# One list of stages for all engines, replaced by a list for each engine

## The edit

The text of the one list is replaced by four, one for each engine; `schedule` takes the engine as a second argument. The banks of the ring are given out by PE's list, and the counts that PE waits for come from the lists of ACT and DVE. In ACT's list, `norm` stands ahead of `probs` of the next pass where it stood behind them. In PE's list, the four `qturn` of a pass no longer stand together. On POOL, `x1_bias` and the first five `split_unit` get stages of their own (`bias`, `splits`): `bias 0` stands between the two key stages, and the splits at the end. Some stages of the start of the experts of batch 1 are also moved. The branch for many keys has the order it had.

```diff
-FEW_KEYS_ORDER = """
-keys 0 0, turn x1T 0, keys 0 1, query 0, kturn 0 0, qstack 0, kv 1 2, kv 1 3, kturn 0 1,
-qturn 0 0, qturn 0 1, qturn 0 2, qturn 0 3, maxima 0 0, maxima 0 1, q 1, maxima 0 2, sum 1, maxima 0 3, linear 1,
-context 1 0, csplit 1 0, qturn2 0 0, qturn2 0 1, turn aoT 1, qturn2 0 2, qturn2 0 3, attended 1,
-probs 0 0 0, qstack 1, keys 1 0, qturn 1 0, qturn 1 1, qturn 1 2, qturn 1 3, maxima 1 0,
-probs 0 0 1, values 0 0 0, maxima 1 1, kturn 1 0, qturn2 1 0,
-probs 0 1 0, turn x1T 1, values 0 0 1, maxima 1 2, keys 1 1, qturn2 1 1,
-probs 0 1 1, values 0 1 0, maxima 1 3, qturn2 1 2, kturn 1 1, query 1, qstack 2, norm 0 0, values 0 1 1,
-qturn2 1 3, qturn 2 0, qturn 2 1, qturn 2 2, qturn 2 3,
-probs 1 0 0, maxima 2 0, norm 0 1,
-probs 1 0 1, values 1 0 0, maxima 2 1, qturn2 2 0,
-probs 1 1 0, values 1 0 1, maxima 2 2, qturn2 2 1,
-probs 1 1 1, values 1 1 0, maxima 2 3, qturn2 2 2, qstack 3, norm 1 0, values 1 1 1, qturn2 2 3,
-qturn 3 0, qturn 3 1, qturn 3 2, qturn 3 3,
-probs 2 0 0, maxima 3 0, norm 1 1,
-probs 2 0 1, maxima 3 1, values 2 0 0, qturn2 3 0, turn oxT 0,
-probs 2 1 0, maxima 3 2, values 2 0 1, qturn2 3 1,
-probs 2 1 1, maxima 3 3, values 2 1 0, project 0, qturn2 3 2, settle 0, norm 2 0, values 2 1 1,
-qturn2 3 3,
-probs 3 0 0, norm 2 1,
-probs 3 0 1, values 3 0 0, turn x2T 0,
-probs 3 1 0, values 3 0 1, route 0, shares 0, experts 1,
-probs 3 1 1, values 3 1 0, experts 2, norm 3 0, values 3 1 1, norm 3 1, experts 3, turn oxT 1,
-experts 2, project 1, experts 3, settle 1, experts 5, turn x2T 1, experts 2, route 1, experts 4,
-shares 1"""
+PE_ORDER = """
+keys 0 0, keys 0 1, turn x1T 0, query 0, kturn 0 0, kv 1 2, kv 1 3, kturn 0 1, qturn 0 0, qturn 0 1, qturn 0 2,
+qturn 0 3, maxima 0 0, maxima 0 1, q 1, sum 1, maxima 0 2, maxima 0 3, linear 1, context 1 0, qturn2 0 0, qturn2 0 1,
+turn aoT 1, qturn2 0 2, qturn2 0 3, attended 1, probs 0 0 0, keys 1 0, values 0 0 0, qturn 1 0, qturn 1 1, qturn 1 2,
+qturn 1 3, maxima 1 0, probs 0 0 1, maxima 1 1, kturn 1 0, probs 0 1 0, qturn2 1 0, turn x1T 1, values 0 0 1,
+maxima 1 2, keys 1 1, qturn2 1 1, probs 0 1 1, values 0 1 0, qturn2 1 2, maxima 1 3, kturn 1 1, query 1, norm 0 0,
+values 0 1 1, qturn2 1 3, qturn 2 0, qturn 2 1, qturn 2 2, probs 1 0 0, maxima 2 0, norm 0 1, probs 1 0 1,
+values 1 0 0, maxima 2 1, qturn2 2 0, qturn 2 3, values 1 0 1, probs 1 1 0, maxima 2 2, qturn2 2 1, probs 1 1 1,
+values 1 1 0, maxima 2 3, qturn2 2 2, qturn 3 0, values 1 1 1, norm 1 0, qturn2 2 3, qturn 3 1, qturn 3 2,
+probs 2 0 0, maxima 3 0, probs 2 0 1, norm 1 1, qturn2 3 0, qturn 3 3, maxima 3 1, values 2 0 0, turn oxT 0,
+probs 2 1 0, values 2 0 1, qturn2 3 1, maxima 3 2, values 2 1 0, probs 2 1 1, maxima 3 3, qturn2 3 2, project 0,
+qturn2 3 3, norm 2 0, probs 3 0 0, values 2 1 1, probs 3 0 1, values 3 0 0, norm 2 1, turn x2T 0, probs 3 1 0,
+values 3 0 1, route 0, experts 1, probs 3 1 1, values 3 1 0, experts 2, norm 3 0, values 3 1 1, norm 3 1, experts 3,
+turn oxT 1, experts 2, project 1, experts 3, experts 6, turn x2T 1, route 1, experts 1, experts 4"""
+ACT_ORDER = """
...
+probs 0 0 1, kturn 1 0, probs 0 1 0, turn x1T 1, qturn2 1 0, qturn2 1 1, probs 0 1 1, qturn2 1 2, kturn 1 1,
+norm 0 0, qturn2 1 3, norm 0 1, qturn 2 0, qturn 2 1, qturn 2 2, probs 1 0 0, probs 1 0 1, qturn2 2 0, qturn 2 3,
+probs 1 1 0, qturn2 2 1, probs 1 1 1, qturn2 2 2, qturn 3 0, norm 1 0, qturn2 2 3, qturn 3 1, qturn 3 2, norm 1 1,
+probs 2 0 0, probs 2 0 1, qturn2 3 0, qturn 3 3, turn oxT 0, probs 2 1 0, qturn2 3 1, probs 2 1 1, norm 2 0,
+qturn2 3 2, qturn2 3 3, probs 3 0 0, norm 2 1, probs 3 0 1, turn x2T 0, probs 3 1 0, route 0, experts 1, probs 3 1 1,
+norm 3 0, experts 2, norm 3 1, experts 3, turn oxT 1, experts 2, experts 4, experts 4, turn x2T 1, experts 2,
+route 1, experts 4"""
+DVE_ORDER = """
...
+maxima 3 0, norm 1 1, maxima 3 1, turn oxT 0, maxima 3 2, maxima 3 3, project 0, norm 2 0, settle 0, norm 2 1,
+turn x2T 0, experts 1, shares 0, norm 3 0, experts 2, norm 3 1, experts 3, turn oxT 1, experts 1, project 1,
+experts 5, settle 1, experts 4, turn x2T 1, experts 2, shares 1, experts 4"""
+POOL_ORDER = """
+keys 0 0, bias 0, keys 0 1, qstack 1, keys 1 0, keys 1 1, bias 1, qstack 2, qstack 3, splits 5"""
+FEW_KEYS_ORDERS = {"pe": PE_ORDER, "act": ACT_ORDER, "dve": DVE_ORDER, "pool": POOL_ORDER}
...
                     elif stage == "keys":
                         for j in passes(kts, at[0]):
                             key_stack(stacked, j, at[1])
                             stacked += 1
-                        if K == 2 and at[1] == K - 1:
-                            x1_bias(at[0])
-                            if at[0] == 0:
-                                for u in range(FREE_UNITS):
-                                    split_unit(u)
                     elif stage == "qstack":
                         query_stack(*at)
...
+                    elif stage == "bias":
+                        x1_bias(*at)
+                    elif stage == "splits":
+                        for u in range(at[0]):
+                            split_unit(u)
```

More of the change, by code:

```diff
@@ new lines @@
+probs 2 1 0, values 2 0 1, qturn2 3 1, maxima 3 2, values 2 1 0, probs 2 1 1, maxima 3 3, qturn2 3 2, project 0,
[3 more added lines that the diff above has]
+ACT_ORDER = """
+turn x1T 0, kturn 0 0, kv 1 2, kv 1 3, kturn 0 1, qturn 0 0, qturn 0 1, qturn 0 2, qturn 0 3, q 1, context 1 0,
@@ new lines @@
+qturn2 0 0, qturn2 0 1, turn aoT 1, qturn2 0 2, qturn2 0 3, probs 0 0 0, qturn 1 0, qturn 1 1, qturn 1 2, qturn 1 3,
+probs 0 0 1, kturn 1 0, probs 0 1 0, turn x1T 1, qturn2 1 0, qturn2 1 1, probs 0 1 1, qturn2 1 2, kturn 1 1,
+norm 0 0, qturn2 1 3, norm 0 1, qturn 2 0, qturn 2 1, qturn 2 2, probs 1 0 0, probs 1 0 1, qturn2 2 0, qturn 2 3,
+probs 1 1 0, qturn2 2 1, probs 1 1 1, qturn2 2 2, qturn 3 0, norm 1 0, qturn2 2 3, qturn 3 1, qturn 3 2, norm 1 1,
+probs 2 0 0, probs 2 0 1, qturn2 3 0, qturn 3 3, turn oxT 0, probs 2 1 0, qturn2 3 1, probs 2 1 1, norm 2 0,
@@ new lines @@
+qturn2 3 2, qturn2 3 3, probs 3 0 0, norm 2 1, probs 3 0 1, turn x2T 0, probs 3 1 0, route 0, experts 1, probs 3 1 1,
+norm 3 0, experts 2, norm 3 1, experts 3, turn oxT 1, experts 2, experts 4, experts 4, turn x2T 1, experts 2,
+route 1, experts 4"""
+DVE_ORDER = """
+turn x1T 0, keys 0 0, keys 0 1, query 0, qstack 0, kv 1 2, kv 1 3, maxima 0 0, maxima 0 1, q 1, sum 1, maxima 0 2,
+maxima 0 3, linear 1, csplit 1 0, turn aoT 1, attended 1, keys 1 0, maxima 1 0, maxima 1 1, turn x1T 1, maxima 1 2,
@@ new lines @@
+keys 1 1, maxima 1 3, query 1, norm 0 0, maxima 2 0, norm 0 1, maxima 2 1, maxima 2 2, maxima 2 3, norm 1 0,
+maxima 3 0, norm 1 1, maxima 3 1, turn oxT 0, maxima 3 2, maxima 3 3, project 0, norm 2 0, settle 0, norm 2 1,
[3 more added lines that the diff above has]
+keys 0 0, bias 0, keys 0 1, qstack 1, keys 1 0, keys 1 1, bias 1, qstack 2, qstack 3, splits 5"""
@@ L153, in expert_stages, with schedule @@
     return out + finish
-def schedule(kts):
+def schedule(kts, engine):
     def gather_pass(j):
@@ L182, in schedule @@
             plan += [("kturn", j, len(kts) - 1)] + ([] if j % 2 else [("query", b)]) + [("qstack", j)] + each("qturn", j)
+            plan += [("bias", 0), ("bias", 1)] if j == 0 else []
             plan += each("maxima", j) + each("qturn2", j) + gather_pass(j)
@@ L188, in schedule @@
     plan = FIRST[:]
-    for stage, *at in stages(FEW_KEYS_ORDER):
+    for stage, *at in stages(FEW_KEYS_ORDERS[engine]):
         if stage == "experts":
@@ L197, in ring_plan, with fills, put @@
 def ring_plan(kts):
[L201 to L207, removed]
+    def fills(stage, at):
+        out = []
+        def put(who, *key):
+            out.append((key, who))
         if stage == "kv":
@@ L250, in ring_plan @@
         elif stage == "in":
-            if at[0] == 0:
-                first_h = len(order)
             put("act_emptied", "h", at[0])
+        return out
+    order = [(("xnT", 0, c), "act_emptied") for c in range(NC)]
+    for stage, *at in schedule(kts, "pe"):
+        if (stage, *at) == ("in", 0):
+            first_h = len(order)
+        order += fills(stage, at)
     tiles, readers, holds = {}, {}, {}
-    counts = {"act_emptied": 0, "dve_emptied": 0, "ox_split": 0, "xt_split": B * NC, "ctx_split": 0}
     for n, (key, who) in enumerate(order):
@@ L260, in ring_plan @@
         holds[bank] = key
-        counts[who] += 1
-        readers[key] = (who, counts[who])
         if n == first_h - 1:
             before_y = {k: holds[k] for k in (4, 5)}
+    counts = {"act_emptied": NC, "dve_emptied": 0, "ox_split": 0, "xt_split": B * NC, "ctx_split": 0}
+    for c in range(NC):
+        readers["xnT", 0, c] = ("act_emptied", c + 1)
+    for engine, signals in (("act", ("act_emptied",)), ("dve", ("dve_emptied", "ox_split", "xt_split", "ctx_split"))):
+        for stage, *at in schedule(kts, engine):
+            if engine == "dve":
+                if stage == "context":
+                    continue
```

(27 more changed lines are left out.)

## The computation

```python
x = _layernorm(x + _L0_attn_ref(x, gamma, beta, Wqkv, Wout))        # linear attention, elu + 1
x = _layernorm(x + _L0_xattn_ref(x, ctx, ctx, mask, Wq, bq, Wk, bk, Wv, bv, Wp, bp))
x = _layernorm(x + _L0_ffn_ref(x, router_w, w1, w2))                # 8 experts, the top 2 of each row weighted

# inside _L0_xattn_ref; the mask is true for the first, valid context rows, and true means shut
attn_raw = jnp.einsum('bhqd,bhkd->bhqk', qh, kh) * SCALE
attn = jnp.where(attn_mask, -jnp.inf, attn_raw)
attn = jax.nn.softmax(attn, axis=-1)
x = jnp.einsum('bhqk,bhkd->bhqd', attn, vh)
# inside _L0_ffn_ref
h = jnp.square(jax.nn.relu(jnp.einsum('td,edw->tew', xf, W1e)))
y = jnp.einsum('tew,ewd->ted', h, W2e)
out = jnp.einsum('ted,te->td', y, combine)
```

## The kernel as it stood

| what | value |
|---|---|
| time, median of 3 runs | 344.24 us (344.12 to 344.42) |
| the profiled execution's own time | 344.41 us |
| its span in the profile | 342.5 us |
| PE busy | 298.8 us (87%) |
| DVE busy | 238.9 us (70%) |
| ACT busy | 150.9 us (44%) |
| POOL busy | 81.9 us (24%) |
| chain that ended last, by engine | PE 70%, DVE 19%, ACT 5%, issue 3% |
| granted PE clock, mean | 0.921 of full |

### Profiler output for the unedited kernel

How to read it: one execution, slowest core, us unless ns; L and a number is a source line. 1 busy time by engine, 2 the same in 40 slices (tenths; PEclk the granted TensorE clock), 3 DMA queues, 4 the chain that set the end, 5 groups by cost and what they waited for, 6 DMA issues and landing times.

```text
span 342.5 us, 5496 instructions
## 1 busy us (share of the span) xinstructions
PE 298.8 (87%) x1927; PEld 242.2 (71%) x1927; DVE 238.9 (70%) x595; ACT 150.9 (44%) x279; POOL 81.9 (24%) x111
## 2 busy tenths in 40 slices
PE   5899699898799798896899979799999999999790
PEld 5778487686467445564467869688889899999670
DVE  6975855987768474688275984957766766567946
ACT  2583216205455575463773234414444444444320
POOL 3034129802205943000000000225434343000000
PEclk9998969889769999589899989989999999999996
DMA  6950400400000030100000000022121100000101
GB/s 198 293 125 2 123 0 1 128 27 3 0 0 2 20 104 6 57 1 1 2 0 2 0 0 2 1 61 64 31 54 41 33 0 3 1 0 2 61 8 65
DMA packets 18868, 13.04 MB, mean 38 GB/s; under 512 B 3856, under 2 KB 18704, under 8 KB 18704
## 3 DMA queue, kind: packets, MB, share of 16 engines
q1 hardware_dynamic: 18832, 12.60, 12.7%
HBM read 11.54 MB, written 1.05 MB: 37 GB/s over the span
## 4 chain that ended last, share of the span: by engine, by line
PE 70%; DVE 19%; ACT 5%; issue 3%; DMA 1%; POOL 1%; SPq 0%; DVEq 0%; ACTq 0%
PE bank L1397 27%; PE bank L1686 19%; PE bank L1626 5%; PE bank L1414 4%; PE bank L1601 3%; DVE mx L1223 3%; PE bank L1538 3%; PE bank L1583 3%; ACT pr L898 2%; PE bank L1460 2%; PE bank L1636 1%; DVE st L984 1%; DVE xr L1012 1%; PE bank L1453 1%; PE bank L1655 1%
## 5 line engine op out<-in xcount | busy, mean ns | idle before, releaser
L918 ACT ACTIVATE xtf<-bank 128x512 f32<-128x512 f32 x48 | 28.7, 598 | 83.5 <-PE bank L1397 83.5
L1298 DVE TENSOR_TENSOR mterm<-xtf 128x512 f32<-128x512 f32 x48 | 35.4, 737 | 37.1 <-ACT xtf L918 36.9
L1223 DVE TENSOR_REDUCE mx<-bank 128x2 f32<-128x512 f32 x64 | 39.8, 683 | 16.6 <-PE bank L1583 16.6
L1686 PE MATMUL bank<-weH,qt 128*128 128x256 f32 x192 | 40.0, 291 | 3.9 <-DVE qt L1303 3.6
L1686 PEld LDWEIGHTS bank<-weH,qt 128*128 128x128 f32 x192 | 32.3, 196 | 6.8 <-DVE qt L1303 5.3
L1303 DVE TENSOR_TENSOR qt<-mterm,qt 128x512 fp32r<-128x512 f32 x48 | 34.2, 712 | 1.6
L678 POOL CAST weH<-raw 128x512 fp32r<-128x512 f32 x12 | 8.8, 733 | 101.5 <-PE bank L1686 101.5
L926 ACT ACTIVATE qt<-xtf 128x512 fp32r<-128x512 f32 x48 | 30.4, 633 | 1.5
L1315 DVE SCALAR_TENSOR_TENSOR xr<-bank,comb,xr 128x256 f32<-128x256 f32 x64 | 26.8, 474 | 1.9 <-PE bank L1686 1.9
L1686 PE MATMUL bank<-weL,qt 128*128 128x256 f32 x96 | 27.6, 288 | 0.0
L1397 PE MATMUL bank<-xtH,weH 128*128 128x512 f32 x48 | 19.5, 407 | 0.0
(11 more groups left out here) (233 smaller groups left out, 725.3 us busy)
## 6 DMA issues: line engine op xcount, KB each, us to landing
raw<-in_L_ffn_w SPq DMA_DIRECT2D x48, 128.0 KB, 2.2
xr<-in_x SPq DMA_DIRECT2D x8, 128.0 KB, 2.9
mterm<-in_mask_Bx1xSxS_bk SPq DMA_DIRECT2D x1, 1024.0 KB, 8.0
out<-xr SPq DMA_DIRECT2D x4, 256.0 KB, 2.3
raw<-in_L_attn_Wqkv SPq DMA_DIRECT2D x3, 256.0 KB, 3.5
cx<-in_ctx SPq DMA_DIRECT2D x2, 256.0 KB, 8.4
raw<-in_L_attn_Wout SPq DMA_DIRECT2D x1, 256.0 KB, 8.2
raw<-in_L_xattn_Wk SPq DMA_DIRECT2D x2, 128.0 KB, 5.3
```

Of the source, the lines that this page charges most:

```text
L918: act.activation(HID[:, n % 2, :], bank("h", n)[:, :], ACT.Relu).then_inc(s["act_emptied"], 1)
L1223: dve.tensor_reduce(m["mx"][:, i, first:first + 3:2, 0], bank("smax", j, i, n)[:, :].rearrange("p (h k) -> p h k", h=2), AX.X, ALU.max).th ...
L1298: chain(dve.tensor_tensor(HLOW[:, n % 2, :], HID[:, n % 2, :], HID[:, n % 2, :], ALU.mult))
L1686: ins = pe.matmul(y, {"H": HHI, "L": HLO}[x_][:, n % 2, i * P:(i + 1) * P], expert_weights(y_, u)[:, D:2 * D], start=(k == 0 and p == 0 an ...
```

## Measured

The kernel now needs 5.1% less time.

| what | before | after |
|---|---|---|
| time, median of the runs | 344.33 us (344.12 to 346.57, 4 runs) | 327.12 us (325.77 to 328.39, 4 runs) |
| ratio, with its 95% interval | | 0.9486 (0.9431 to 0.9541) |
| span of the profiled execution | 342.5 us | 325.1 us |
| PE busy | 298.8 us | 292.8 us |
| PE not busy (span less busy) | 43.7 us | 32.3 us |

The change made the kernel 17.2 us faster. Every engine runs as many instructions as before. The span fell by 17.4 us: 11.4 us of it is time in which PE was not busy, and 6.0 us is PE's busy time for the same instructions. An execution at a lower granted clock and over 1.5% above the fastest of its kernel is called slow: ratios leave it out, and the trace of the changed kernel with its copies put back is of one (330.61 us, clock 0.918).

The account below looks back on a forecast made before the run. The prediction took PE to bound the kernel, losing time in short stands for other engines. Its terms, 5.5 + 0.5 + 1 - 2 = 5 us, took 344.2 us to 339.2 us, range 335 to 343.5.

Parts of the forecast that it names:

- 5.5 + 0.5 - 2: Forecast terms in us: copy waits net 5.5 back, experts' low-part waits 0.5 back, new waits from query turns 2 lost.
- PE bounds the kernel, and its largest stand is for the copy of attended values: Attention passes: PE is busy most of the time; its turns stood 7.5 us in six waits for ACT's copy.
- With the copy ahead of the exponentials PE finds it done: ACT's list in the passes: most of 7.5 us returns, about 2 us given back for later exponentials, net 5.5 us.
- New waits take back some 2 us: Passes: query turns spread between score products and meeting six banks of the ring cause new waits, costing some 2 us.
- Waits of the experts for DVE's low part: Experts: three waits, 4.9 us, tied to DVE's routing and settling chains, which move but keep their length; 0.5 us gained.
- The clock, 1 us counted: After a busy PE stretch the clock fell to 0.59, losing about 4 us; a denser PE may avoid it, 1 us counted.
- POOL's five splits: Weight splits on POOL move behind the last query stack; POOL idles from 140 to 150 us, so they should be ready.

Follow-up runs that it names:

- copies put back: The changed kernel with the same four ACT copies of attended values behind the exponentials and turns again: 327.70 us, ratio 0.9498.
- the copies alone: The kernel before with only four copies (norm 0 1, 1 1, 2 0, 3 0) moved earlier in ACT's list: 340.81 us, ratio 0.9894.
- the tail alone: The kernel before with the changed order of PE, ACT and DVE from turn x2T 0 on, early norm 3 0 included: 339.38 us, ratio 0.9860.
- the kernel with copies, tail and start: The changed kernel with PE's order from probs 0 0 0 to turn x2T 0, and ACT's query turns, as before: 335.96 us, ratio 0.9751.
- the query turns together: The changed kernel with the query turns of passes 2 and 3 standing together again on PE and ACT: 328.25 us, ratio 0.9556.
- The four experiments with the old order: Kernel before with early copies (0.9894) or changed tail (0.9860); changed kernel with PE's old passes order (0.9751), or that with query turns spread (0.9834).

## Afterwards

### Why the prediction was right in direction and too small by 12 us

The main cause of the measured gain is PE's own order in the attention passes. With only PE's order in the passes put back to the old one (ACT's query turns with it), the changed kernel took 336.0 us (ratio 0.975) and not 327.1 us (0.949), 8.8 us of the 17.2 us. With the copies early in both orders, two of PE's turns of attended values differ, since the new order puts other work of PE in front of them while ACT does its exponentials: `norm 2 1`, whose wait of 2.40 us went, and `norm 1 0`, whose wait of 1.18 us became 0.33 us. The rest of the 8.8 us is mostly PE's busy time for the same matmuls. In the two traces it was 75.0 us at a clock of 0.83 with the old order and 66.7 us at 0.93 with the new one. How the order does that is not shown.

The second cause is the order at the start of the experts, which alone brought the kernel before to 0.986 of its time, about 4 to 5 us. ACT's early copies, alone in the old order, gave 0.989, 2.4 to 3.6 us. With PE's new order they gave nothing clear of the spread (327.7 us without, 327.1 us with them). The start (scores of pass 0, POOL's list) was not run by itself. The ratios of the copies alone and the tail alone multiply to 0.9756, and the kernel with copies, tail and start reached 0.9751. Each of these ratios is good to about 0.006, 2 us, so a gain of the start of a microsecond or two can be neither shown nor excluded.

By kind of time, the forecast's 5 us were 4 us less of PE's stands (5.5 + 0.5 - 2) and 1 us of clock. Measured in the traces were 11.4 us less of stands (5.6 in the passes, 3.9 behind them, 1.9 ahead of them) and 6.0 us of busy time.

Point by point:

- **PE bounds the kernel, and its largest stand is for the copy of attended values: right.** 7.5 us in six waits became 1.1 us in two.
- **"With the copy ahead of the exponentials PE finds it done", and so most of 7.5 us come back: this is the step that failed.** It took one cure for all six waits, and looked at ACT's list only. With four copies moved forward and all else as before, the waits for the moved copies went, 3.1 us, so where the cure applies it works as forecast. But 4.4 us stayed, for three copies that the change moves ahead of no exponential, and 2.4 to 3.6 us were gained where the forecast had 5.5 us. The longest wait, 2.40 us before PE's turn at 164.14 us, was for `norm 2 1`, and that copy stands behind four exponentials in both lists of ACT. It went because PE does `values 2 1 1`, `probs 3 0 1` and `values 3 0 0` ahead of that turn. Both orders of PE stand in the diff, but the forecast read them for the query turns alone.
- **"New waits take back some 2 us": wrong in sign.** The reordering of PE was booked as a cost of 2 us. It was the largest gain, 8.8 us. The query turns, which the change's name speaks of, were neither a cost nor a gain that could be measured: standing together again, with all else as changed, they gave 328.3 us.
- **Waits of the experts for DVE's low part, "I count 0.5 us": mis-sized.** The two long ones were 2.0 and 2.6 us, and the tail's order alone removed them. In the traces PE's stands behind the passes fell by 3.9 us. The chains of settling and routing were said to keep their length. That of settling did, but that of the shares of batch 1 fell from 5.1 to 3.8 us (216.85 to 221.91 us, and 191.93 to 195.75 us): two of its products took 0.48 and 1.15 us before, while POOL worked on weights, and 0.19 us each after. And the chains stand at other places among the expert stages of DVE's list: `settle 1` behind 12 of them where it was 11, and `shares 1` behind 18 where it was 22, and so sooner after the route. The forecast took an unchanged length for an unchanged wait. How much of the 4.6 us is due to the places and how much to the shorter chain was not measured apart.
- **The clock, 1 us counted: mis-sized, 6.0 us of busy time in the whole span, and partly open.** In the stretch from the first scores to the turn of x2 the granted clock was 0.87 before and 0.93 after. This means less time at the lower of its two levels, 1.2 GHz, and PE's busy time fell by 5.9 us for the same matmuls. Before, PE had been busy 7.77 of 10 us ahead of ten microseconds at 0.59. After, the two windows from 130 to 150 us show PE busy 9.45 and 9.49 us at clocks 0.83 and 1.00. The Trainium skill, "TensorE: Matmul & The Clock Gate", Part 1, says that the hardware sets the clock "based on how busy the PE has been recently". The four windows agree with that, but windows this wide are no rule for it: before, PE was also busy 7.62 of 10 us from 110 to 120 us, and the ten microseconds behind were at 1.00. No run held all else fixed and changed only the stands. Between executions of the same kernel the clock moved as well. With its copies put back, the changed kernel showed only 0.82 in this stretch and took 77.4 us for it, where the old order of PE took 84.5 us at 0.83: the higher clock is a part of what the new order gives, not all.
- **POOL's five splits, moved to the end of its list, cost nothing: right.** No wait of PE for POOL's weights appears in the trace after.

Here are the windows that this rests on (us, busy time and instructions of PE, weight loads, DVE, ACT, POOL, then PE clock, DMA share, GB/s), two of the kernel after and two of the kernel before:

```profile
130.00:140.00 10.00, 9.45 (x60) 5.78 (x60) 7.25 (x16) 7.48 (x16) 2.29 (x3) 0.83 0.25 78
140.00:150.00 10.00, 9.49 (x78) 6.38 (x76) 9.20 (x27) 5.75 (x13) 0.00 (x0) 1.00 0.00 0
```

```profile
110.00:120.00 10.00, 7.62 (x57) 5.02 (x55) 4.80 (x10) 5.11 (x10) 8.33 (x9) 1.00 0.08 21
120.00:130.00 10.00, 9.61 (x72) 4.61 (x68) 7.21 (x16) 7.18 (x14) 3.56 (x4) 1.00 0.28 85
```

### What to carry to other kernels

When one engine waits for another that works through its list in order, there are two cures: let the other engine do that piece earlier, or give the waiting engine something else to do first. Here the second alone left 2.2 of 7.5 us of the wait, the first alone 4.4 us, and with the second in place the first gave nothing clear of the spread. When the lists of a bound engine are compared, take each of its waits in the trace, find the stage that waited, and read what stands between it and the stage that feeds it in the old and in the new list. Do this also for the waits behind long chains of small operations, whose place may count as well as their length.

### What was not expected of the hardware

The granted clock and with it the time differ between executions of one kernel on one chip. The changed kernel with the copies put back took 323.66 us at a mean clock of 0.949 and 328.02 us at 0.940. The kernel before took 341.64 us at 0.930 and 344.25 us at 0.921. The three kernels with PE's new order in the passes (the change, the copies put back, the query turns together) ran at 0.929 to 0.949, but for one execution of 330.61 us at 0.918. The four experiments with the old order ran at 0.910 to 0.936. This suggests that the order shifts the clock, but the ranges overlap, and differences of under 1% between such kernels need several executions.

A small product on DVE took longer while POOL worked. The same operation on 128x32 elements took 0.48 and 1.15 us in the kernel before, where it overlapped POOL's cast (0.63 us) and subtraction (1.32 us) of weights, and 0.19 us where POOL stood still. The kernel before with ACT's early copies alone shows the same 0.48 and 1.15 us. That POOL is the reason is argued from the overlap in time; no run changed POOL's work alone.
